# Weight splits, PSUM banks and orders of the engines in a state-space token mixer with a mixture of low-rank experts

### Which function is being tuned?

```python
# h: S4D convolution kernel of the tokens (16, 128, 1024), then joined with the text rows -> (16, 256, 1024)
h = _L0_tok_ref(...)
h = jnp.concatenate([h, txt], axis=1)
h = h + _L0_attn_ref(_layernorm(h), ...)
h = h + _L0_ffn_ref(_layernorm(h), ...)

# _L0_attn_ref: project 1024 -> 128, four layers, project back
h = jnp.einsum('blv,dv->bld', x, Win) + bin
def body(h, p):
    y = jax.nn.silu(layernorm(h, l1w, l1b))
    y = sconv(y, pr + 1j * pi, lr + 1j * li)     # complex recurrence along the 256 rows
    h = h + y * scl
    y = layernorm(h, l2w, l2b)
    y = jax.nn.silu(jnp.einsum('bld,fd->blf', y, w1) + b1_)
    y = jnp.einsum('blf,df->bld', y, w2) + b2_
    return (h + y, None)
h, _ = jax.lax.scan(body, h, xs)
return jnp.einsum('bld,vd->blv', layernorm(h, lnl_w, lnl_b), Wout) + bout

# _L0_ffn_ref: a base product and low-rank experts, 2 of 8 picked by a gate
gate_logits = jnp.einsum('bsd,ed->bse', x, gate_w)
weights, selected = jax.lax.top_k(gate_logits, 2)
weights = jax.nn.softmax(weights, axis=2)
result = jnp.einsum('bsd,od->bso', x, base_w) + base_b
w_full = jnp.sum(jax.nn.one_hot(selected, 8) * weights[..., None], axis=2)
low = jnp.einsum('bsd,erd->ebsr', x, lora_A)
result = result + 2.0 * jnp.einsum('ebsr,eor,bse->bso', low, lora_B, w_full)
```

### Which lines change?

- The weights are laid out with the output weights first. Three parts are split in each of the steps 0 to 7 (one, or in step 0 all three, beside the layer's own work): ScalarE makes three high parts, POOL two low parts and VectorE one, at the end of its step. POOL makes the last three low parts after the layers' last step, two of them after it waits for `z_lo`.
- The transposes of the FFN half go to bank 7 instead of bank 1, and VectorE no longer waits for `y2` before it writes bank 1.
- TensorE: in even steps the state is added right behind the first transposes, and all products of `back` come after `center_mix`; in odd steps the first FFN product goes before the state half's transposes, and `back` ahead of the state. Instead of 8 idle-time products (4 in step 2), there are 4 in steps 4 and 6.
- The sums of the output weights move to steps 2 and 3, the sum of the bias to step 7.
- The rotation tables: one doubling more in the first stage, others in steps 0 and 1, the longest doublings of layer 1 on VectorE.
- Last stage: POOL adds the base bias to a tile's row after the gate's low-rank input is made, not together with the reciprocal root; the rows of tiles 2 and 3 get their first bias there too. VectorE makes the second tile's level and residual ahead of the normalization, and in the first tile TensorE does chunk 3 before it waits for the gate.

```diff
--- before.py
+++ after.py
@@ -67,9 +67,9 @@
 AG = ER + EXPERTS
 HALF = 512
 HALVES = VOC // HALF
-WF_BASE, WF_AG = 0, KC * VOC
-WF_OUT = WF_AG + KC * AG
-WF_B = WF_OUT + VOC
+WF_OUT, WF_BASE = 0, VOC
+WF_AG = WF_BASE + KC * VOC
+WF_B = WF_AG + KC * AG
 N_WF = WF_B + VOC
 LOADS, SPLITS = DEPTH * BATCH, 3
 LOAD_RING = 4
@@ -431,6 +431,7 @@
             double(pool, step, rot, rotation_products, slice(0, EARLY_LAYERS), EARLY, SEQ // 4)
             first_states()
             row_rstd(0, slice(0, BATCH))
+            double(pool, step, rot, rotation_products, slice(EARLY_LAYERS, DEPTH), EARLY, SEQ // 8)
             row_rstd(1, slice(BATCH, BATCH + 1))
 
         @block.vector
@@ -818,6 +817,7 @@
         b2_row = buf("b2_row", [P, DEPTH, DIM])
         conv_im = buf("conv_im", [P, SEQ])
         rotated = conv_im[:].rearrange("p (k m) -> p k m", k=2)
+        rotated_late = kT[:, KC:KC + 2]
         conv_re = buf("conv_re", [P, SEQ])
         warm = buf("layers_warm", [P, 1])
         eps_part = buf("eps_part", [P, 1])
@@ -873,12 +873,12 @@
         r_ps = pair(6)
         late_proj_ps = banks[:, 5, 0:P]
         late_rows_ps = [banks[:, b] for b in (6, 7)]
-        weights_ps = [banks[:, 6 + k % 2].rearrange("p (c d) -> p c d", d=DIM) for k in range(1 + DEPTH)]
+        weights_ps = [banks[:, b].rearrange("p (c d) -> p c d", d=DIM) for b in (6, 7, 6, 5, 6)]
 
         def t_ps(k, u):
 
             if u < UNITS - 1:
-                return banks[:, 1 if k else 2, 0:SEQ]
+                return banks[:, 7, SEQ:2 * SEQ] if k else banks[:, 2, 0:SEQ]
             if k:
                 return banks[:, 4, SEQ:2 * SEQ] if u == UNITS - 1 else None
             return banks[:, 2, 0:SEQ] if u == UNITS - 1 else banks[:, 0 if u == UNITS else 3, SEQ:2 * SEQ]
@@ -953,7 +954,7 @@
         stored = sem(ctx, "stored")
         block = ctx.enter_context(nc.Block())
 
-        LATE_NEEDED = [0, 4, 6, 7]
+        LATE_NEEDED = [0, 1, 3, 4]
 
         def halves(i):
 
@@ -976,6 +977,8 @@
             return place_of(load)[:, k], slice(n * WF_PIECE, (n + 1) * WF_PIECE)
 
         GATE_STEPS = 9
+        POOL_LOWS, PIECES = SPLITS - 1, LOADS * SPLITS
+        ROT_DVE_STEPS = 4 * 2 * (EARLY_LAYERS + 1)
 
         def slots(eng, slot):
 
@@ -992,18 +995,16 @@
                 sp.dma_start(bias[:, k], row_bias[k:k + 1].to_broadcast([P, VOC])).then_inc(bias_in[k], 16)
 
             for n in range(LOADS):
-                if n == 1:
+                if n == LOAD_RING - 1:
                     load_bias(0)
-                if n == LOAD_RING - 1:
                     sp.wait_ge(weights_done, 1 + DEPTH)
                 if n == LOAD_RING + 1:
                     sp.wait_ge(late_projected, 1)
+                    sp.wait_ge(rot_dve_steps, ROT_DVE_STEPS)
                     load_bias(1)
                 if n >= LOAD_RING:
-                    done = SPLITS * (n - LOAD_RING + 1)
-                    sp.wait_ge(lo_made, done - done // GROUP)
-                    if done >= GROUP:
-                        sp.wait_ge(lo_dve_made, done // GROUP)
+                    sp.wait_ge(lo_made, POOL_LOWS * (n - LOAD_RING + 1))
+                    sp.wait_ge(lo_dve_made, n - LOAD_RING + 1)
                 at = SPLITS * WF_PIECE
                 sp.dma_start(place_of(n), experts[:, n * at:(n + 1) * at].rearrange("p (k w) -> p k w", k=SPLITS)
                              ).then_inc(load_in[n % LOAD_RING], 16)
@@ -1033,20 +1034,36 @@
                 pool.wait_ge(late_ve_made, 1)
                 pool.tensor_tensor(late_rstd[:], late_ve[:], minus_half[:, 0:1], ALU.pow).then_inc(late_rstd_made, 1)
 
+            def biased_half(t, h):
+                pool.wait_ge(bias_in[0], 16)
+                ins = pool.tensor_tensor(row[:, t, half(h)], row[:, t, half(h)], bias[:, 0, half(h)], ALU.add)
+                if h == HALVES - 1:
+                    ins.then_inc(row_b_made, 1)
+                else:
+                    ins.then_inc(row_half_made, 1)
+
             def biased_row(t):
                 pool.tensor_tensor(row[:, t], row[:, t], bias[:, 0], ALU.add).then_inc(row_b_made, 1)
 
-            def row_part(t):
+            def row_scale(t):
                 pool.wait_ge(r_ve_made, t + 1)
                 pool.tensor_tensor(r_rstd[:, t:t + 1], r_ve[:], minus_half[:, 0:1], ALU.pow).then_inc(r_rstd_made, 1)
+
+            def row_bias(t):
                 if t == 0:
                     pool.wait_ge(bias_in[1], 16)
                 pool.wait_ge(row_level_made, t + 1)
                 pool.tensor_tensor(row[:, t], row[:, t], bias[:, 1], ALU.add).then_inc(h2_b_made, 1)
 
             def slot(t, p, after):
+                pool.wait_ge(low_made, made(t, 1))
+                row_bias(t)
+                if t == 0:
+                    biased_row(2)
                 if after > 0:
-                    row_part(t + 1)
+                    row_scale(t + 1)
+                if t == 0:
+                    biased_row(TILES - 1)
 
             pool.memset(eps_part[:], (EPS / DIM) ** 0.5).then_inc(eps_made, 1)
             count = [0]
@@ -1058,11 +1075,8 @@
                 pool.wait_ge(rot_steps, count[0])
 
 
-            late = {0: [(slice(EARLY_LAYERS, DEPTH), EARLY, 16), (slice(EARLY_LAYERS, DEPTH), 16, 32)],
-                    1: [(slice(EARLY_LAYERS, DEPTH), 32, 64), (slice(1, 2), 64, SEQ)],
-                    2: [(slice(2, DEPTH), 64, 128)],
-                    3: [(slice(2, 3), 128, SEQ)],
-                    4: [(slice(3, 4), 128, SEQ)]}
+            late = {0: [(slice(EARLY_LAYERS, DEPTH), SEQ // 8, SEQ // 4), (slice(2, DEPTH), SEQ // 4, SEQ // 2)],
+                    1: [(slice(2, 3), SEQ // 2, SEQ), (slice(3, 4), SEQ // 2, SEQ)]}
             for i in range(UNITS):
                 one, two = halves(i)
                 if first_leads(i):
@@ -1076,20 +1090,22 @@
                     pool.sem_inc(late_rotations, 1)
                     if i == 0 and n == 0:
                         late_row_rstd()
-                if i >= 2:
-                    for k in range(GROUP - 1):
-                        split_low((i - 2) * GROUP + k)
-                if i > UNITS - TILES:
-                    pool.wait_ge(bias_in[0], 16)
-                    biased_row(i - (UNITS - TILES) - 1)
+                if i > 0:
+                    for k in range(POOL_LOWS):
+                        split_low((i - 1) * SPLITS + k)
+                if i >= UNITS - HALVES:
+                    biased_half(0, i - (UNITS - HALVES))
+            split_low(PIECES - SPLITS)
 
             pool.sem_inc(row_b_made, RING)
             pool.sem_inc(h2_b_made, RING)
             row_rstd(0, UNITS)
             row_rstd(1, UNITS - 1)
             pool.wait_ge(z_lo_made, 2)
-            biased_row(TILES - 1)
-            row_part(0)
+            for k in range(1, SPLITS):
+                split_low(PIECES - SPLITS + k)
+            biased_row(1)
+            row_scale(0)
             row_rstd(0, UNITS + 1)
             slots(pool, slot)
 
@@ -1212,6 +1228,7 @@
                 dve.scalar_tensor_tensor(level[:, t:t + 1], level_ps, bias_mean, mv[:, at, 0:1], ALU.add, ALU.add).then_inc(level_made, 1)
 
             def residual(t):
+                dve.wait_ge(row_half_made, 1)
                 dve.wait_ge(row_b_made, made(t))
                 dve.wait_ge(level_made, t + 1)
                 for h in range(HALVES):
@@ -1230,8 +1247,8 @@
                     dve.wait_ge(r_rstd_made, t)
                 dve.tensor_scalar(r_ve[:], r_mv[:, 1:2], EPS, None, ALU.add).then_inc(r_ve_made, 1)
 
-            def row_low(t, p):
-                for h in range(HALVES):
+            def row_low(t, p, hs=range(HALVES)):
+                for h in hs:
                     dve.wait_ge(x_hi_made, half_made(t, h))
                     dve.tensor_tensor(x_lo[:, p, half(h)], x_ps[:, half(h)], x_hi[:, p, half(h)].bitcast(F32), ALU.subtract
                                       ).then_inc(x_lo_made, 1)
@@ -1274,14 +1291,10 @@
                     normalize(0, one)
                 if i == 0:
                     late_row_stats()
-                if i >= 2:
-                    split_low((i - 1) * GROUP - 1)
                 l = one // BATCH
                 if one % BATCH == 0 and l >= EARLY_LAYERS:
                     dve.wait_ge(late_rotations, LATE_NEEDED[l])
                 dve.wait_ge(y_made, one + 1)
-                if two is not None:
-                    dve.wait_ge(y2_made, two + 1)
                 dve.tensor_tensor(turned_y, y.unsqueeze(1).to_broadcast([P, 2, SEQ]), rot[:, :, l], ALU.mult).then_inc(turned_y_made, 1)
                 if i == 0:
                     late_row_moments()
@@ -1296,6 +1309,12 @@
                 for part, conv in enumerate((conv_re[:], conv_im[:])):
                     dve.wait_ge(gain_made, 2 * one + part + 1)
                     dve.tensor_tensor(conv, gain[:, part], rot[:, part, l], ALU.mult).then_inc(conv_made, 1)
+                if i > 0:
+                    split_low(i * SPLITS - 1)
```

(105 more changed lines are left out.)

### Where does the old version spend its time?

How to read it: one execution, slowest core, us unless ns; L and a number is a source line. 1 busy time by engine, 2 the same in 40 slices (tenths; PEclk the granted TensorE clock), 3 DMA queues, 4 the chain that set the end, 5 groups by cost and what they waited for, 6 DMA issues and landing times. The chain is left out here.

```text
span 227.1 us, 3603 instructions; the slowest of 8 cores (224.6 to 227.1 us)
## 1 busy us (share of the span) xinstructions
PE 187.6 (83%) x1186; PEld 165.5 (73%) x1186; DVE 139.1 (61%) x322; ACT 122.2 (54%) x307; POOL 128.4 (57%) x211
## 2 busy tenths in 40 slices
PE   0055299989978869999999999927889999999994
PEld 0055199979977758799799788826778888888882
DVE  0999999898957724755856774716324634634402
ACT  3999477979553687879778787640203003003000
POOL 3858879999953457899999987441004004004000
PEclk9999569999999997999999999995999999999999
DMA  4895000000002860434270000000001101101102
GB/s 83 161 314 201 1 1 3 0 0 3 0 0 40 227 211 4 129 83 157 113 248 7 3 1 0 3 1 0 0 0 49 47 0 45 51 0 42 50 0 92
DMA packets 4385, 13.45 MB, mean 59 GB/s; under 512 B 912, under 2 KB 1296, under 8 KB 4112
## 3 DMA queue, kind: packets, MB, share of 16 engines
q1 hardware_dynamic: 4368, 13.24, 19.5%
HBM read 11.14 MB, written 2.10 MB: 58 GB/s over the span
## 5 line engine op out<-in xcount | busy, mean ns | idle before, releaser
L1575 PE MATMUL banks<-wf,x_hi 128*128 128x512 f32 x128 | 37.5, 410 | 0.0
L737 PE MATMUL k_ps<-xs,ys 128*128 128x128 f32 (+1 forms) x256 | 32.1, 287 | 5.1 <-POOL ys L382 4.3
L737 PEld LDWEIGHTS k_ps<-xs,ys 128*128 128x128 f32 x256 | 31.4, 204 | 5.9 <-issue 5.8
L1575 PEld LDWEIGHTS banks<-wf,x_hi 128*128 128x128 f32 x128 | 24.3, 196 | 5.5
L1045 POOL TENSOR_TENSOR row<-row,kT 128x1024 f32<-128x1024 f32 x4 | 9.5, 2385 | 26.9 <-ACT row L1405 26.9
L1575 PE MATMUL banks<-wf,x_lo 128*128 128x512 f32 x64 | 21.2, 403 | 0.0
L1535 PE MATMUL banks<-y2l,w 128*128 128x256 f32 x64 | 17.3, 418 | 0.7 <-ACT y2l L1353 0.4
L382 POOL TENSOR_TENSOR ys<-w_im,n 128x512 f32<-128x512 f32 x16 | 17.2, 1080 | 0.5
L1030 POOL TENSOR_TENSOR wf<-wf_raw,wf 128x472 fp32r<-128x472 f32 x14 | 17.2, 1253 | 0.5 <-POOL rot L108 0.5
L1362 ACT ACTIVATE s<-banks,b_sb 128x256 f32<-128x256 f32 x32 | 14.3, 474 | 5.6 <-PE banks L1535 5.5
L1025 POOL TENSOR_TENSOR l_rstd<-var,minus_half 128x2 f32<-128x2 f32 x18 | 12.6, 704 | 7.6 <-ACT squares L1331 7.6
(11 more groups left out here) (222 smaller groups left out, 460.4 us busy)
## 6 DMA issues: line engine op xcount, KB each, us to landing
wf_raw<-in_experts SPq DMA_DIRECT2D x6, 708.0 KB, 5.4
out<-row SPq DMA_DIRECT2D x8, 256.0 KB, 2.0
w_raw<-in_experts SPq DMA_DIRECT2D x2, 708.0 KB, 4.9
row<-in_txt SPq DMA_DIRECT2D x2, 512.0 KB, 8.0
w<-in_w_t SPq DMA_DIRECT2D x1, 1024.0 KB, 10.9
w_raw<-in_w_n SPq DMA_DIRECT2D x1, 1024.0 KB, 12.7
kT<-in_row_bias SPq DMA_DIRECT2D x2, 512.0 KB, 7.4
win_sb<-in_win_n SPq DMA_DIRECT2D x1, 512.0 KB, 5.3
```

The source lines that it names most:

```text
L737: mm = pe.matmul(to, y[:, r, part, h:h + 2].rearrange("p h b c -> p (h b c)"), x[:, r, h:h + heads].rearrange("p h b a -> p (h b a)"), sta ...
L1575: mm = pe.matmul(dst[:, half(h)], x, w, start=(start and k == 0), stop=(stop and k == 2))
```

### How long did it take before?

| | |
|---|---|
| time, median of 3 runs | 229.54 us (229.1 to 231.08) |
| the profiled execution, its own time | 228.87 us |
| its span on the slowest core (core 0) | 227.1 us |
| spans of the other cores | 224.6 to 225.2 us |
| mean granted TensorE clock, core 0 | 0.955 |
| busy: TensorE, VectorE, ScalarE, POOL | 83%, 61%, 54%, 57% |
| chain that ended last | TensorE 30%, issue 1%, VectorE 0% |
| layers | about 70 to 139 us |
| last stage | about 139 to 227 us |

### Faster or slower?

Run time went up by 4.5%.

The changed kernel took 239.74 us (239.69 to 239.87, 4 runs), beside 229.32 us of the kernel before: a ratio of 1.0451, 95% interval 1.0378 to 1.0525. It is slower by 10.4 us, where 7.8 us less was forecast. An execution in which the cores of one die alone ran long and at a lower clock is left out of the ratios; of the runs told of here there was one, in the last experiment.

What follows compares the result with a forecast made beforehand. It took back-to-back TensorE work in the last stage, with holes only at its entry, and serial layers as the bounds: 229.54 - 8.7 (entry) + 0.9 (layers) = 221.7 us, between 219.0 and 225.0.

Steps and rivals of the forecast that it cites:

- The entry of the last stage: Start of the last stage: TensorE's idle time and the slow clock after it go, gate wait partly filled; 8.7 us saved.
- a hole of 5.2 us: Last stage's entry: with the second level made before the normalization, TensorE need not stop; 5.2 us saved.
- the 2.4 us of slow clock behind it: After TensorE's idle time at the last stage's entry: 5.90 us at clock 0.60 becomes about 3.5 us; 2.4 us saved.
- 1.1 us of the wait for the gate: Before the gate's transpose: one more chunk of six products fills about 1.1 us of a 1.39 us wait.
- The layers: Layer steps: freed even-step waits against moved weight sums, a bias sum and longer rotation work; net 0.9 us slower.
- the longer rotation work of POOL and VectorE in step 1: Step 1 of the layers: a cost counted within the net 0.9 us slower, with no size of its own.
- The way to a slower kernel that was named: Layers: fewer idle-time products let the clock fall over six steps, costing about 15 us, giving 236 us; slower: chance 0.02.

Runs made afterwards that it cites:

- the last experiment: Changed kernel with 20 idle-time products in step 2 and two more ScalarE copies ending step 2: 226.0, 226.2, 226.5 and 235.8 us; ratio without the fourth 0.9885.

### Why was the prediction wrong?

**The main cause.** The changed kernel took 239.7 us because TensorE's clock dropped to 0.81 at about 111 us and stayed there to the end (all eight cores of the profiled execution); it had been 1.00 there before. In one of its four executions four cores kept a mean clock of 0.95 to 0.96 and were done after 222.7 to 223.2 us, the other four, at 0.85, after 237.7 to 237.9 us: this level costs about 15 us. In the profiled execution two falls of the clock to 0.50 came ahead of it, within about 13 us: one behind a hole of 4.9 us in step 2 of the layers, one behind 1.8 us of idle time in step 3, where the change had taken out eight idle-time products. With eight such products put back in step 3, and the long hole left, the kernel took 224.7 us and the clock was 1.00 from 102 us on; with 20 in step 2 alone it took 224.0 us, and with both 222.7 us. One fall alone was not enough at either place: with step 2 filled and the idle time of step 3 lengthened to 3.6 us, the clock fell on all eight cores, came back to 1.00, and the kernel took 226.0 to 226.5 us in three executions of four. So this clock and the second fall before it cost 15.0 us (239.7 - 224.7). In the profiled cores about 8.7 us of them are in the last stage: from the second tile's level product to the last addition it took 75.2 us, against 66.5 us with step 3 filled.

**The entry of the last stage: right.** The forecast said that taking POOL's row pass out of the way and making the second level ahead of the normalization closes a hole of 5.2 us, spares the 2.4 us of slow clock behind it, and fills 1.1 us of the wait for the gate, 8.7 us in all. With only this part of the change the kernel took 220.5 us against 229.3 us: 8.8 us. The holes were gone as forecast; that the two numbers agree to 0.1 us is luck, as the interval of the measured saving is 6.8 to 10.1 us.

**The layers: the step that failed.** The forecast put them at 0.9 us slower in sum, and named the longer rotation work of POOL and VectorE in step 1 without pricing it by itself; the idle-time products taken out stood in the sum at nothing. From the kernel with the last stage's part alone to the changed one it is 19.2 us (239.7 - 220.5). It began with that rotation work. VectorE had a split and eight small operations there while POOL split too. The last two of the eight took 2.52 us where the same pair took 0.61 us in the kernel before at another place. VectorE came free at 94.65 us, with the variances of the step ready since 89.2 and 90.5 us. Not all of this was VectorE's: POOL's own split came ahead of the reciprocal roots, which were ready at 92.2 us only. With the tables made by POOL, nearly as before, the kernel took 219.2 us, so the rest of the layers' change is worth 1.3 us (220.5 - 219.2) and not a loss. With the doubling on VectorE and the clock held it was 222.7 us, so the wait costs 3.5 us; with the low clock behind the hole let in, 224.7 us, 2.0 us more.

The account: 229.3 - 8.8 (entry) - 1.3 (rest of the layers) + 3.5 (doubling's wait) + 2.0 (low clock behind the hole) + 15.0 (second fall and 0.81) = 239.7 us. The parts are differences between whole kernels in the order named, and the kernel at 219.2 us still has one short low stretch of its own. The kernel before had medians of 228.1 to 229.5 us beside the experiments, so the parts of 1 to 2 us are rough.

**The contention.** That these VectorE operations were stretched only while POOL's split ran is what the trace shows: the pair ahead of them, of half the length, took 0.48 us beside POOL's small roots. The Trainium skill, SBUF — State Buffer, section "Who interferes with whom", says that a VectorE instruction with two SBUF inputs contends with a GpSimd instruction that reads SBUF. The trace agrees for the pair that read tables and products: 2.52 us against 0.61 us. No run here took the two apart in place, so what it alone is worth stays open.

**The way to a slower kernel that was named.** The forecast saw one: the clock falling in the layers because of fewer idle-time products, at 236 us, with 2 chances in 100 for any slower kernel. Half of this is what happened. Step 3 lost its eight idle-time products, the clock fell there, and eight of them put back were worth 15.0 us. Even with the hole of step 2 gone the clock fell in step 3, on three cores with the old tables and on five with step 2 filled. What the forecast had wrong is where and how the loss comes. In the profiled executions no kernel fell to 0.50 in the later steps 4 to 7, where the number was cut too, so it was not a fall to 0.50 in six steps. The fewer products alone cost little, too: the kernel with the old tables has the same reduced number and took 219.2 us. The loss came from the fall of step 3 together with the one behind the hole, as a level of 0.81 that outlasted the layers by about 90 us. That 236 us lies near 239.7 us is luck.

**A rival that fell.** That the steadier, denser load brings 0.81 by itself: the kernel with the last stage's part alone (220.5 us) and the one with both idle times filled (222.7 us) have no idle time at the entry of the last stage, and both hold 1.00 on all eight cores from 94 us on.

**What stays open.** What sets the 0.81 off is shown only in part: why two falls, and how near to each other. The kernel before had a low stretch at 81 to 91 us (0.83) on the profiled core alone, and one at the entry of the last stage on all eight (0.74 to 0.87 between 149 and 162 us), about 60 us apart, and no 0.81 after them. Nor do two falls on a core settle it, as far as is known: of the execution in which four cores stayed fast only mean clocks are on record, so whether those four fell twice too can't be told. Nor is a second fall the only way: of the kernel with one long idle time in step 3, one execution of four ended at 235.8 us, with the cores of one die at a mean clock of 0.89 to 0.90. None of the 25 executions on record of the kernel before had such cores. And the changed kernel itself was not timed again beside the experiments, which ran on three chips, with the kernel before at 228.1 to 229.5 us; that the chip has no part in the 0.81 is not shown. What the profiled executions show is that two falls on all cores were followed by 0.81 on both dies, and one fall on neither; whether two falls at any other place would do the same wasn't tried.

### What carries over to other kernels?

Look for the idle times of TensorE that a change may open, and price them by what the clock does afterwards on all cores, not by their length: here 1.8 us of idle time, about 10 us after a hole of 4.9 us, led to 15 us. Before idle-time products are taken out, look at whether the wait that they covered is gone: here eight of them, 1.95 us of TensorE's time, were worth 15 us. Where a wait can't be avoided, fill it with products that nobody reads, and compare; here this separated the wait (3.5 us) from the clock (17 us). And before work is moved to a second engine because it has room on average, look at what its neighbour does in that very stretch.

### What did the runs show of the hardware?

- A third level of TensorE's clock, 0.81, beside 0.50 and 1.00. In the profiled execution it came on all eight cores within some 3 us and lasted for over 120 us, to the end of the kernel. At it, 18 products of 128x512 took 4.73 us instead of 4.21 us, which is 12% more and not the 23% that the clock alone would give.
- The Trainium skill, TensorE: Matmul & The Clock Gate, section "Seeing it yourself", tells of such a level: a peak-current limiter that takes a whole die to 13/16 of the clock once three of its cores run dense products, for as long as the load lasts. The trace agrees in the level (13/16 is 0.8125) and in that it covers whole dies. Another execution of the same kernel does not: two cores of each die had mean clocks of 0.85, the other two 0.95 to 0.96. What starts it differs as well: eight kernels here ran dense products on all eight cores, and in the profiled executions seven of them held 1.00 in the last stage from 165 us on, about 50 us and more of products without a pause; only the one with two falls close together went to 0.81. Here the measurement decides.
- A single fall and return costs little. Behind a hole of 4.9 us the low clock lasted for about 6 us and cost about 2.0 us (224.7 us with it, 222.7 us without, timed on different chips).
